# A 16-batch block (gated recurrence, cross-attention, sign-weight feed-forward): weight preparation split anew over the engines, layer waits split in halves, and a new order of steps

## The edit

The means of w_a, w_i, w_gate and w_down are no longer subtracted in a pass of their own: ScalarE adds the negative mean as the bias of its magnitude pass, and the first ternary pass adds it before it multiplies; w_v alone is still centred by a pass. The three ternary passes clip at other places (at ROUND - 1 and ROUND + 1 after rounding) and stay three. The sums of w_gate and w_down move from VectorE to ScalarE (step `w:g1`), and the ternary passes of w_down from VectorE to POOL (step `w:down`). The semaphores are split accordingly. Layer 1 waits for h0's first two steps before its first half and for the other two before its second, and layer 2 for h1's in the same way. The tables TIMES and BEGIN are new, and so the order of steps on each engine, in all batches, and the slots of the rings.

```diff
@@ TIMES
-    w:s V-478.88 P-418.9 | w:m V-233.31 A-335.78 P-239.8 | w:a V-140.22 | w:iv V-8.92 | w:g1 V-131.73 P-3.44
-    w:g2 V-12.53 A-10.39 P12.85 | w:gate V35.16 | w:down V39.11 | w:bv P73.77 A78.32 | w:bias P87.08 V99.85
-    w:mask V80.1 S-74.71 | w:sgn V47.89 | w:k0 V71.86 | w:k2 V54.66 | w:k1.0 A51.04 | w:k1.1 A57.97 | w:k1.2 A87.6
-    w:k1.3 A116.07 | w:rope G22.67 P24.43 A0.45 | w:bqk P39 A49.94 | w:wk G37.27 | w:wq G43.01 | loadx S76.36
-    loadc S85.33 | scale A0 G20.62 V21.31 | stat1 G31.46 | round V28.63 | xqT P33.45 A34.05
-    iv0 P38.19 A41.31 V43.73 | iv1 P39.93 A46.92 V43.24 | a P35.51 A35.66 | aT P37.8 A38.45 | sq A47.64
-    ivT P41.32 V48.52 | cum V49.57 | recur V50.51 | rec P52.46 A57.82 V51.67 | max2 V51.75 | stat2 G72.59
-    round2 V52.48 | rqT P64.32 A63.11 | gate0 P65.22 A67.73 V57.36 | gate1 P66.62 A70.4 V58.32 | stat3 G80.11
-    round3 V60.18 | sqT0 P71.7 A73.75 | sqT1 P71.78 A73.93 | down P73.35 V78.28 | bn V79.56 G96.73 | x1 V81.87
...
+    w:s V-490.836 P-435.055 | w:m V-316.376 A-315.985 P-286.298 | w:a V-222.72 | w:iv V34.705
+    w:g1 A-65.735 P-41.948 | w:g2 V21.738 A17.927 P14.366 | w:gate V43.418 | w:down G67.695 | w:bv P85.13 A93.026
+    w:bias P86.563 V106.971 | w:mask V23.828 S-96.917 | w:sgn V24.593 | w:k0 V103.825 | w:k2 V95.218
+    w:k1.0 A63.892 | w:k1.1 A66.601 | w:k1.2 A100.547 | w:k1.3 A105.12 | w:rope G29.806 P-31.223 A21.936
+    w:bqk P32.258 A49.605 | w:wk G66.106 | w:wq G93.907 | loadx S89.165 | loadc S71.748 | scale A0 G22.25 V12.479
+    stat1 G56.876 | round V33.228 | xqT P30.016 A43.373 | iv0 P41.603 A47.092 V55.747 | iv1 P43.454 A47.843 V55.763
+    a P34.774 A43.827 | aT P40.948 A45.902 | sq A48.596 | ivT P47.007 V56.854 | cum V56.858 | recur V56.961
+    rec P58.537 A65.16 V59.664 | max2 V60.285 | stat2 G74.346 | round2 V60.41 | rqT P69.723 A74.937
+    gate0 P70.638 A77.266 V61.942 | gate1 P71.645 A77.7 V62.121 | stat3 G88.87 | round3 V64.552
+    sqT0 P75.827 A81.091 | sqT1 P75.99 A81.902 | down P76.72 V78.715 | bn V80.475 G104.764 | x1 V81.296
+    kT P51.271 A57.189 | v P51.318 A67.898 | rotk G83.391 | kp A79.195 V74.322 G93.838 | kput S69.488 | kget S77.767
...
@@ -314,10 +316,10 @@
             "g_in", "rows_in", "wkv_in", "wq_in", "wo_in", "mask_in", "sv_in", "k0_in", "k1_in", "k2_in"))
         N_ROWS = 2 * 16
 
-        sum_asked, abs_asked, abs_act, sum_done, less = (
-            sem(n) for n in ("sum_asked", "abs_asked", "abs_act", "sum_done", "less"))
-        consts, iva_s, gd_s, sgn_s, k0_s, k1_s, k2_s, st_k, st_q = (
-            sem(n) for n in ("consts", "iva_s", "gd_s", "sgn_s", "k0_s", "k1_s", "k2_s", "st_k", "st_q"))
+        sum_asked, sum_act, abs_asked, abs_act, sum_done, mean_s, spread_g = (
+            sem(n) for n in ("sum_asked", "sum_act", "abs_asked", "abs_act", "sum_done", "mean_s", "spread_g"))
+        consts, iva_s, gate_w, down_w, sgn_s, k0_s, k1_s, k2_s, st_k, st_q = (
+            sem(n) for n in ("consts", "iva_s", "gate_w", "down_w", "sgn_s", "k0_s", "k1_s", "k2_s", "st_k", "st_q"))
         bvT_p, bvT_s, bo_p, bo_s, mask_s_, mask_out = (
             sem(n) for n in ("bvT_p", "bvT_s", "bo_p", "bo_s", "mask_made", "mask_out"))
         spread_s, turn_p, turn_s, bcol_p, bcol_s, wk_s, wq_s = (
@@ -495,6 +497,14 @@
                                              b.rearrange("p (h i e) -> p e i h", h=H, e=2), 1.0, None, ALU.mult)
                 ins.then_inc(spread_s, 1)
 
+            def down_weights(g):
+                pool.wait_ge(spread_g, 1)
+                w = w5s[4]
+                own.settle(pool.tensor_scalar(w, w, wstat[:, 2, 4:5], wstat[:, 7, 4:5], ALU.add, ALU.mult))
+                own.settle(pool.tensor_scalar(w, w, ROUND, ROUND - 1.0, ALU.add, ALU.max))
+                pool.tensor_scalar(w_down[:, :, :], w.rearrange("p (k n) -> p k n", n=D), ROUND + 1.0, -ROUND,
+                                   ALU.min, ALU.add).then_inc(down_w, 1)
+
             def in_order(dst, raw, arrived, times, made):
 
                 pool.wait_ge(arrived, times * 16)
@@ -539,7 +549,7 @@
                 own.settle(pool.tensor_tensor(s[:, 14, :], s[:, 13, :], s[:, 11, :], ALU.mult))
                 own.settle(pool.tensor_scalar(s[:, 14, :], s[:, 14, :], 1.0 / CAP, 1e-5, ALU.mult, ALU.max))
                 if g == 0:
-                    pool.wait_ge(gd_s, 1)
+                    pool.wait_ge(spread_g, 1)
                 pool.tensor_scalar(s[:, 15, :], s[:, 14, :], wsk[:, 3:4], 1.0, ALU.mult, ALU.mult).then_inc(sc2.sem, 1)
 
             def stat3(g):
@@ -602,7 +612,7 @@
                                              ALU.mult, ALU.mult)
                 ins.then_inc(rstd3_s.sem, 1)
 
-            steps = {"w:rope": spread, "w:wk": lambda g: in_order(w_k, kt1, wkv_in, 2, wk_s), "w:wq": lambda g: in_order(w_q, qt1, wq_in, 1, wq_s),
+            steps = {"w:rope": spread, "w:down": down_weights, "w:wk": lambda g: in_order(w_k, kt1, wkv_in, 2, wk_s), "w:wq": lambda g: in_order(w_q, qt1, wq_in, 1, wq_s),
                      "scale": scale, "stat1": stat1, "stat2": stat2,
                      "stat3": stat3, "bn": norm1, "xb": xb, "rotk": rotk, "kp": kparts_, "rotq": rotq,
                      "bn2": norm2, "bn3": norm3}
@@ -615,10 +625,18 @@
             act.wait_ge(consts, 2)
 
             def magnitudes(some, made):
+                act.wait_ge(mean_s, 1 if some[0] == 0 else 2)
                 for n, i in enumerate(some):
-                    act.wait_ge(less, i + 1)
-                    ins = act.activation(spare[n][:, 0:w5s[i].shape[1]], w5s[i], ACT.Abs, accum_out=wstat[:, 3, i:i + 1])
+                    ins = act.activation(spare[n][:, 0:w5s[i].shape[1]], w5s[i], ACT.Abs, bias=wstat[:, 2, i:i + 1],
+                                         accum_out=wstat[:, 3, i:i + 1])
                 ins.then_inc(made, 1)
+
+            def sums(g):
+                act.wait_ge(abs_act, 1)
+                for n, i in enumerate((3, 4)):
+                    act.wait_ge(w_in[i], 16)
+                    ins = act.activation(spare[n], w5s[i], ACT.Copy, accum_out=wstat[:, 0, i:i + 1])
+                ins.then_inc(sum_act, 1)
 
             def value_bias(g):
                 act.wait_ge(bvT_p, 1)
@@ -787,7 +805,7 @@
                                          bias=nb3[i][:, n:n + 1])
                 ins.then_inc(yn_s.sem, 1)
 
-            steps = {"w:m": lambda g: magnitudes((0, 1), abs_act), "w:g2": lambda g: magnitudes((3, 4), abs_act),
+            steps = {"w:m": lambda g: magnitudes((0, 1), abs_act), "w:g1": sums, "w:g2": lambda g: magnitudes((3, 4), abs_act),
                      "w:bv": value_bias, "scale": squares1, "xqT": lambda g: unround(g, "xqT", flat(xqT)),
                      "iv0": lambda g: input_gate(g, 0), "iv1": lambda g: input_gate(g, 1), "a": decay_raw, "aT": decay,
                      "sq": complement, "rec": squares2, "rqT": lambda g: unround(g, "rqT", flat(rqT)),
@@ -914,7 +932,7 @@
 
             def gate_(g, n):
                 if n == 0 and g == 0:
-                    pe.wait_ge(gd_s, 1)
+                    pe.wait_ge(gate_w, 1)
                 pe.wait_ge(*ringA.emptied(g, "rqT"))
                 projected(g, f"gate{n}", w_gate, (0, F_GATE), rqT, [n])
 
@@ -925,7 +943,7 @@
 
             def down_(g):
                 if g == 0:
-                    pe.wait_ge(gd_s, 2)
+                    pe.wait_ge(down_w, 1)
                 pe.wait_ge(*ringA.emptied(g, "sqT0"))
                 pe.wait_ge(*ringA.emptied(g, "sqT1"))
                 projected(g, "down", w_down, (0, D), sqT, [0, 1])
@@ -1057,12 +1075,13 @@
             def layer1(g, m, part):
                 name, e = f"l1_{m}.0", part // 2
                 if part == 0:
-                    if m == 0:
-                        for i in range(KT // 2):
-                            pe.wait_ge(*ringC.emptied(g, f"l0_{i}"))
-                        if g == 0:
-                            pe.wait_ge(k1_s, KT // 2)
+                    if m == 0 and g == 0:
+                        pe.wait_ge(k1_s, KT // 2)
                     take(g, ringC, name)
+                if m == 0 and part < 2:
+
+                    for i in (2 * part, 2 * part + 1):
+                        pe.wait_ge(*ringC.emptied(g, f"l0_{i}"))
                 for i in range(part % 2 * KT, (part % 2 + 1) * KT):
                     ins = pe.matmul(bankC[ringC.slot(g, name)][:, e * T:(e + 1) * T],
                                     w_1[:, i // 2, (2 * m + e) * P:(2 * m + e + 1) * P], (h0h, h0l)[i % 2][:, i // 2, :],
@@ -1073,11 +1092,12 @@
             def layer2(g, part):
                 n = part // 2
                 if part == 0:
-                    for i in range(KT // 2):
-                        pe.wait_ge(*ringC.emptied(g, f"l1_{i}.0"))
                     if g == 0:
                         pe.wait_ge(k2_s, 1)
                     take(g, ringC, "l2.0")
+                if part < 2:
+                    for i in (2 * part, 2 * part + 1):
```

(76 more changed lines are left out.)

## What the kernel has to compute

```python
def bit_linear(x, w):
    x_scale = clip(max(abs(x), axis=-1), 1e-05, None)
    x_q = clip(round(x / x_scale * 127.0), -128, 127)
    w_c = w - mean(w)
    w_scale = clip(mean(abs(w_c)), 1e-05, None)
    w_q = clip(round(w_c / w_scale), -1, 1)
    return x_q @ w_q.T * (w_scale * x_scale / 127.0)

# part 1: recurrence and gated layer; w_a, w_i, w_v 256x256, w_gate 512x256, w_down 256x512
h = rms_norm(x, g_pre)
a = sigmoid(bit_linear(h, w_a) + decay_bias)
signal = sqrt(clip(1 - a*a, 1e-8)) * sigmoid(bit_linear(h, w_i)) * bit_linear(h, w_v)
rec = scan(a, signal)
y = x + rec + bit_linear(silu(bit_linear(rms_norm(rec, g_post), w_gate)), w_down)
x = layernorm(x + y)
# part 2: attention of 16 heads over ctx with rotary tables, x = layernorm(x + attention(x, ctx))
# part 3: x = layernorm(x + s2 * (relu(s1 * (relu(s0 * [x,-x]@K0)*2)@K1)*2)@K2), K0, K1, K2 of +1/-1,
#         widths 256 -> 1024 -> 1024 -> 256
```

## Where the time went without the edit

| | |
|---|---|
| time, median of 3 (lowest to highest) | 923.17 us (923.05 to 923.18) |
| the profiled execution: its own time, span in the trace | 922.5 us, 920.3 us |
| mean granted TensorE clock | 0.969 |
| busy share: TensorE, VectorE, ScalarE, POOL | 88%, 73%, 59%, 30% |
| chain that ended last: TensorE, VectorE, ScalarE, DMA | 56%, 22%, 7%, 6% |

### Profiler output for the unedited kernel

The page is one execution under the profiler, slowest core; times in us unless marked ns, Lnnn a source line. Parts: engine busy times, 40 slices in busy tenths (PEclk is TensorE's granted clock), DMA queues, the critical chain, the costliest instruction groups (busy, mean ns, idle before and its releaser), DMA issues.

```text
span 920.3 us, 17624 instructions
## 1 busy us (share of the span) xinstructions
PE 814.1 (88%) x6731; PEld 640.9 (70%) x6762; DVE 671.1 (73%) x1265; ACT 538.4 (59%) x896; POOL 277.6 (30%) x473
## 2 busy tenths in 40 slices
PE   1655889999999999999999999999999999897966
PEld 1433568786878777787867777777878677775755
DVE  7756578695969687786959696878869596966332
ACT  2635665748484756757484847567574848372421
POOL 6441314142332405151423324051514233221001
PEclk9956799999999999999999999999999999999999
DMA  9023150606042241507051422415070513333000
GB/s 287 0 64 64 41 87 2 127 2 126 13 92 49 59 81 41 100 2 139 2 120 20 88 52 61 79 42 98 3 138 2 120 19 65 53 54 63 1 13 23
DMA packets 52513, 57.42 MB, mean 62 GB/s; under 512 B 7856, under 2 KB 48848, under 8 KB 49360
## 3 DMA queue, kind: packets, MB, share of 16 engines
q1 hardware_dynamic: 52432, 56.31, 30.0%
HBM read 39.24 MB, written 16.79 MB: 61 GB/s over the span
## 4 chain that ended last, share of the span: by engine, by line
PE 56%; DVE 22%; ACT 7%; DMA 6%; issue 5%; POOL 3%; SPq 0%; ACTq 0%; DVEq 0%; POOLq 0%
PE bankC L1067 15%; PE bankA L872 7%; PE slotB L990 6%; PE bankA L1003 6%; DVE nmax L1345 6%; PE bankA L937 6%; PE bankA L863 4%; DMA out<-x 4%; PE bankC L1052 4%; DVE h0l L1389 3%; PE bankC L1082 3%; PE slotB L971 2%; PE slotB L1022 2%; DVE st L1260 1%; DVE xg L1207 1%
## 5 line engine op out<-in xcount | busy, mean ns | idle before, releaser
L1067 PE MATMUL bankC<-h0h,w 128*128 128x256 f16 x1024 | 231.1, 272 | 6.6 <-DVE h0l L1389 6.6
L1067 PE MATMUL bankC<-h0l,w 128*128 128x256 f16 x1024 | 230.7, 272 | 0.0
L1345 DVE TENSOR_REDUCE nmax<-slotB 128x4 f32<-128x1024 f32 x128 | 154.1, 1218 | 8.0 <-PE slotB L971 7.0
L754 ACT ACTIVATE pr<-slotB 128x1024 f32<-128x1024 f32 x128 | 128.9, 1031 | 22.1 <-PE slotB L990 21.2
L1067 PEld LDWEIGHTS bankC<-h0h,w 128*128 128x128 f16 x1024 | 99.7, 97 | 22.5 <-issue 9.6
L1067 PEld LDWEIGHTS bankC<-h0l,w 128*128 128x128 f16 x1024 | 100.0, 98 | 11.5
L990 PE MATMUL slotB<-q_st,k_st 99*128 99x256 bf16 x512 | 78.4, 276 | 2.9 <-DMA q_st<-m_lo 2.2
L971 PE MATMUL slotB<-k_st,q_st 97*128 97x256 bf16 x512 | 76.7, 276 | 3.8 <-DVE nmax L1345 2.7
L651 ACT ACTIVATE rqT<-bankA,cst 128x512 bf16<-128x512 f32 x16 | 11.0, 687 | 111.8 <-PE bankA L863 111.8
L551 POOL TENSOR_SCALAR rstd<-mv 128x2 f32<-128x2 f32 x48 | 9.2, 191 | 219.5 <-DVE mv L1290 218.4
L779 ACT ACTIVATE h0h<-bankC 128x512 f16<-128x512 f32 x64 | 38.2, 597 | 60.9 <-PE bankC L1052 60.9
(11 more groups left out here) (204 smaller groups left out, 1805.0 us busy)
## 6 DMA issues: line engine op xcount, KB each, us to landing
k_st<-scr SPq DMA_DIRECT2D x96, 128.0 KB, 4.6
q_st<-scr SPq DMA_DIRECT2D x96, 128.0 KB, 4.4
scr<-kpart SPq DMA_DIRECT2D x16, 384.0 KB, 3.7
scr<-qpart SPq DMA_DIRECT2D x16, 384.0 KB, 2.8
x<-in_x SPq DMA_DIRECT2D x16, 256.0 KB, 2.9
cT<-in_ctxT SPq DMA_DIRECT2D x16, 256.0 KB, 3.9
out<-x SPq DMA_DIRECT2D x16, 256.0 KB, 4.1
pr<-in_k SPq DMA_DIRECT2D x1, 1024.0 KB, 9.6
```

The lines of the kernel that those rows point to most:

```text
L754: act.activation(pr[i % 2][:, c, :, :].rearrange("p h s -> p (h s)"), slotB[ringB.slot(g, name)][:, :], ACT.Exp, scale=DH ** -0.5).then_in ...
L1067: ins = pe.matmul(bankC[ringC.slot(g, name)][:, e * T:(e + 1) * T], w_1[:, i // 2, (2 * m + e) * P:(2 * m + e + 1) * P], (h0h, h0l)[i % 2] ...
L1345: dve.tensor_reduce(nmax[:, hg * HG * NT + n:(hg + 1) * HG * NT:NT], slotB[ringB.slot(g, name)][:, :].rearrange("p (h s) -> p h s", s=S), ...
```

## Timing with the edit

Faster: a run takes 1.7% less time than it did.

The kernel after takes 907.39 us (median of 4, 906.92 to 909.05) against 923.17 us before: ratio 0.9829 (95% interval 0.9810 to 0.9849), 15.8 us less. Its profiled execution took 906.92 us, span 905.1 us, mean granted clock 0.964.

What follows compares the result with a forecast made beforehand. TensorE was taken to set the pace over most of the run, with one chain gating the first batch. Gains of 3.0 + 1 + 3 + 0.5 = 7.5 us, less 1.5 us of losses, left 6 us: 917 us, range 907 to 927.

Steps and rivals of the forecast that it cites:

- That the new order is worth zero, less 1.5 us of losses: Steady part: TensorE's other waits, such as 7.1 us for xg, were taken at zero gain; 1.5 us came off for losses.
- That halving the waits gives 3 us in the steady part: Steady part: layer 1's first half no longer waits for its input's last part, saving 3 of 5.0 us for h0l.
- That the beginning gives 4 us: Weight preparation before the first batch: 3.0 us of VectorE's sums and subtractions leave the chain, plus an estimated 1 us.
- That the tail gives 0.5 us: End of the run, where one batch is alone: a gain of 0.5 us.
- The strongest way to the slower side: Steady part, some 750 us: TensorE's idle share grows from 3.3% to 5%, 12.5 us, ending at 928; slower had chance 0.19.
- The granted clock: Beginning, 0.50 between 50 and 60 us: the new beginning may add or take a few us, which widens the range.

## Looking back

### Why the prediction was wrong: the direction held, the steady part was sized at a sixth of what it gave

Predicted were 917 us (907 to 927), a gain of 6 us; measured were 907.39 us, a gain of 15.8 us, at the very edge of the range.

The main cause of the outcome is in the repeated batches, where 9.0 of the 15.8 us were won. Three things make it together: layers 1 and 2 wait for half of their input, POOL adds the output bias behind the next scale, where it doesn't hold up VectorE's small operation ahead of the rounding, and ScalarE copies the row maxima ahead of the keys' first part. Put into the kernel before, these three alone gave 909.17 us (ratio 0.9854). The halved waits alone gave 920.15 us (ratio 0.9968), halved waits with the bias moved 925.04 us (1.0018), halved waits with the maxima moved 918.13 us (0.9946). So the halves alone brought 3 us; on top of them the bias's move by itself lost some 5 us, the maxima's by itself gained some 2, and both together gained 10 more.

What the bias's move takes away is a hold of VectorE. In the kernel before, its 128x2 operation ahead of the second rounding took a median of 1024 ns, in the kernel after 150 ns. The chain that ended last passed through the held operation in 10 of the 12 batches between the first and the thirteenth store before, and in none after.

Point by point:

- **That the new order is worth zero, less 1.5 us of losses: this step failed.** The forecast had TensorE wait 7.1 us for xg (the rounded input of a transposition) and 5.0 us for h0l (the low part of layer 0's output). It put the first at zero and took 3 us of the second, so that the steady part was to give 1.5 us net; it gave 9.0 us. What stood behind the wait for xg was not looked at: VectorE's 128x2 operation ran into POOL's addition of 1.27 us and ended with it. That is 0.87 us of VectorE's time in nearly every batch on the way to the rounding for which TensorE waits, and the list of waits calls it work.
- **That halving the waits gives 3 us in the steady part:** with the halves alone the whole kernel gained 3.0 us, with an interval of some 2 us either way. The size was right for them alone, and the reason incomplete: they removed the waits for h0l, and the waits for xg grew from 7.1 to 13.4 us, so the gain beyond that was handed on. They are also what the order stands on. In the kernel after, waits for the whole input, as before, cost 88 us (995.24 us): layer 2 then waits 3.3 us in each of 13 batches for the low part that VectorE writes late.
- **That the beginning gives 4 us:** the first transposition of xg came 3.70 us earlier (20.24 for 23.94) and the first store 4.5 us earlier. With the new weight preparation alone the kernel took 919.97 us, 3.2 us less by the ratio. The step held in its size. The limit that took over was not in the forecast: the chain now waits for the rotary table's DMA until 12.43 us and then for POOL, whose spreading of the tables and biases ends at 18.14 us.
- **That the tail gives 0.5 us:** from the thirteenth store to the end it was 1.7 us. Mis-sized, and small. No run took the tail by itself.
- **The strongest way to the slower side,** an idle share of TensorE that grows to 5%, did not come: busy time between 400 and 800 us rose from 386.61 to 388.43 us. It was a real risk of the order, though: the new order with the old weight preparation, its layers waiting for the whole input, took 997.33 us.
- **The granted clock** was 0.50 between 50 and 60 us in both kernels, and its mean 0.969 before and 0.964 after. It doesn't explain the gain.

Why moving the bias needs the other move: POOL's rotation of the keys stands behind the addition and comes 1.27 us later. The figures are of the kernel before with the halved waits and the bias moved. ScalarE's first part of the keys waited 18.5 us in all for that rotation (4.5 us with the halves alone), the row maxima stood behind it on ScalarE, VectorE waited 14.6 us for them (0.7 us before the move), and TensorE 8.3 us for the rounding of sg. With the maxima ahead, VectorE's wait and TensorE's leave the list.

On the collision, the Trainium skill, SBUF — State Buffer, section "Who interferes with whom", says that a VectorE instruction with two inputs in SBUF contends with a GpSimd instruction that reads SBUF. The trace agrees: both inputs of the 128x2 operation lie in SBUF, POOL's addition started at 243.86 us and the operation at 244.12, and they ended at 245.13 and 245.14 us. The same section says, of VectorE's two-port mode, that whoever issues first gets the shared ports for the whole instruction. Here POOL started first and lost nothing: its 16 additions took 1260 to 1270 ns in the kernel before.

The kernel after is not free of it. Its operation ahead of the third rounding (128x2, one tensor input) has a median of 609 ns and a maximum of 1008, against 147 ns before; in one batch it started at 246.28 us and ended at 246.89, and POOL's addition for the keys ran from 245.59 to 246.86. That goes with the new wait for sg, 8.4 us in 13 batches. In whole batches VectorE's busy time is the same, 39.8 us (313.62 us over 7.87 batches before and 318.11 over 7.99 after, between 400 and 800 us): the order moved collisions from where they set the time to where they cost less. It did not remove them all. With the three edits alone VectorE's busy time fell by 8.8 us over twelve batches against the halved waits alone (478.00 to 469.22 us), and the operation ahead of the third rounding took a median of 148 ns.

What stays open: the share of the tail and of each other move of the new order. No run has the two moves without the halved waits, so whether they need them in the old order is not shown. Nor was ScalarE's move taken back in the kernel after; the bias's was, and cost 4.4 us, some 3 us either way. The three edits reach 49.99 us between stores and the full order 50.09 (one trace each), so no gain of the other moves in the steady part shows. The intervals of the runs, some 2 us either way, don't settle more.

### What to carry to other kernels

A list of waits doesn't show an engine that is held inside an instruction. Compare the durations of small operations with their own minimum, those first that stand on the chain that ended last: a 128x2 operation at 1.02 us instead of 0.15 us is a wait, and an operation of another engine that ends at the same moment is the first suspect. Moving that one away, as here, shows whether it is the cause. When one step is moved away from such a collision, follow what stood behind it on its own engine through the next two engines before the gain is booked: here halved waits gave 920.15 us, with the first move 925.04 us, and with a second move beside it 909.17 us. And an order of steps is only as good as the waits that it was made for; with waits for the whole input the new order lost 75 us against the kernel before.

### What the runs showed of the hardware

- A short VectorE operation with both inputs in SBUF (128x2 float32) was held to the end of a POOL addition over 128x512 float32 in SBUF that had started before it: a median of 1024 ns for 150, in the kernel before. POOL's addition kept its 1260 to 1270 ns. A VectorE operation with one tensor input (128x2) took a median of 609 ns for 147 in the kernel after; in the one batch looked at it ended 0.03 us after POOL's. In the beginning of the kernel before, its first subtraction on 128x512 float32 elements took 1428 ns and the next 475 ns, while POOL's multiplication for xg ran from 7.84 to 9.10 us.
- VectorE's reductions of PSUM showed no such hold: in the kernel before the 91 reductions of 128x1024 scores between 200 and 800 us took 1203 to 1227 ns.
- Waits of 3.3 us that recur in each batch also cost clock: between 400 and 600 us the granted clock was 0.97 with them and 1.00 without, with TensorE busy for 182.54 of 200 us. The same 5045 matmuls between the first and the thirteenth store took 606.66 us of busy time with them and 584.07 without.
